# The copies of turned rows into mov go from ScalarE to VectorE, and one load goes from SyncE's queue to ScalarE's

**Profile.** The page is one execution under the profiler, slowest core; times in us unless marked ns, Lnnn a source line. Parts: engine busy times, 40 slices in busy tenths (PEclk is TensorE's granted clock), DMA queues, the critical chain, the costliest instruction groups (busy, mean ns, idle before and its releaser), DMA issues.

```text
span 272.8 us, 6346 instructions
## 1 busy us (share of the span) xinstructions
PE 240.7 (88%) x2282; PEld 219.6 (80%) x2282; DVE 164.2 (60%) x558; ACT 185.6 (68%) x562; POOL 185.2 (68%) x176
## 2 busy tenths in 40 slices
PE   4599994996579998999499999995999899959996
PEld 1244664996579997999499999895999898959995
DVE  3999999899994299483655491736154917270000
ACT  5766467960589657894486759954895699458903
POOL 5777877777787788777777877778777777720000
PEclk9999997999999999999979999999799999997999
DMA  5988788952510110101001111011101010200000
GB/s 147 398 227 191 179 177 236 365 209 50 171 12 14 20 25 11 15 16 29 12 14 17 27 14 14 13 32 13 14 12 32 12 14 10 33 5 1 0 17 1
DMA packets 19796, 19.10 MB, mean 70 GB/s; under 512 B 4810, under 2 KB 18134, under 8 KB 19261
## 3 DMA queue, kind: packets, MB, share of 16 engines
q1 hardware_dynamic: 13755, 12.13, 16.0%
q0 software_dynamic: 6016, 6.66, 10.8%
q10 hardware_dynamic: 2, 0.00, 0.0%
HBM read 13.32 MB, written 4.52 MB: 65 GB/s over the span
## 4 chain that ended last, share of the span: by engine, by line
POOL 50%; PE 18%; issue 16%; DMA 8%; DVE 4%; SPq 1%; ACT 1%; POOLq 1%
POOL rows L385 50%; PE tps L831 7%; PE tps L868 5%; DMA T<-udram,vidx 3%; PE zps L887 3%; DMA weights<-in_w 2%; DVE V L640 2%; DMA idx<-in_ids 2%; DVE V L646 2%; DMA rows<-in_tbl,idx 1%; PE tps L950 1%; PE mps L923 1%; PE tps L914 1%; PE mps L847 0%; PE wps L847 0%
## 5 line engine op out<-in xcount | busy, mean ns | idle before, releaser
L385 POOL DMA_INDIRECT rows<-in_tbl,idx x160 | 173.0, 1081 | 48.8 <-issue 48.5
L868 PE MATMUL tps<-mov,prod 128*121 128x108 f32 (+1 forms) x1024 | 100.9, 261 | 16.5 <-ACT mov L679 16.5
L868 PEld LDWEIGHTS tps<-mov,prod 128*121 128x121 f32 (+1 forms) x1024 | 99.5, 176 | 18.0 <-ACT mov L679 10.4
L679 ACT COPY mov<-emb 32x256 f32<-32x256 f32 (+1 forms) x128 | 50.4, 394 | 26.8 <-DVE emb L541 25.4
L887 PE MATMUL zps<-T,V 121*128 121x128 f32 (+1 forms) x480 | 55.8, 277 | 3.1 <-DVE V L646 2.3
L887 PEld LDWEIGHTS zps<-T,V 121*128 121x128 f32 (+1 forms) x480 | 54.3, 192 | 4.7 <-issue 4.7
L563 DVE TENSOR_TENSOR prod<-emb 128x480 f32<-128x480 f32 (+2 forms) x80 | 39.0, 520 | 0.0
L541 DVE STREAM_TRANSPOSE emb<-rows 128x416 f32<-128x416 f32 (+2 forms) x24 | 16.1, 672 | 28.9 <-DMA rows<-in_tbl,idx 28.9
L704 ACT COPY T<-tps 121x272 f32<-121x272 f32 x64 | 24.6, 385 | 5.1 <-PE tps L868 3.6
L571 DVE TENSOR_TENSOR prod<-emb 128x32 f32<-128x32 f32 (+3 forms) x192 | 26.5, 196 | 0.0
L708 ACT COPY T<-tps 64x224 f32<-64x224 f32 x64 | 21.6, 337 | 2.1 <-PE tps L868 0.6
(11 more groups left out here) (81 smaller groups left out, 219.1 us busy)
## 6 DMA issues: line engine op xcount, KB each, us to landing
udram<-scratch SPq DMA_DIRECT2D x22, 169.0 KB
rows<-in_tbl,idx POOLq DMA_INDIRECT x166, 2.5
weights<-in_w SPq DMA_DIRECT2D x2, 832.0 KB, 8.4
scratch<-in_pids SPq DMA_DIRECT2D x1, 1152.0 KB, 6.1
top<-in_top SPq DMA_DIRECT2D x1, 1028.0 KB, 7.0
dense<-in_dense SPq DMA_DIRECT2D x1, 770.0 KB, 10.7
V<-in_picked SPq DMA_DIRECT2D x1, 768.0 KB, 8.5
small<-in_small SPq DMA_DIRECT2D x1, 657.5 KB, 10.7
```

The lines of the kernel that those rows point to most:

```text
L385: nc.gpsimd.indirect_dma_start(out=rows[par][:, f * K:(f + 1) * K], out_offset=None, in_=tables[FIELDS[f]], in_offset=bass.IndirectOffsetO ...
L679: last = nc.scalar.copy(mov[h][g * K:(g + 1) * K, :, g, 1 + f0:1 + f1], emb[par][g * K:(g + 1) * K, h * U_HALF:(h + 1) * U_HALF, f0:f1])
L868: last = nc.tensor.matmul(tps[bk][0:RN[c], v * w:(v + 1) * w], prod[h][:, u, R0[c]:R0[c] + RN[c]], mov[h][:, u, :, M0[c]:M0[c] + MN[c]], s ...
```

**Old kernel.**

- time, median of 3 runs (lowest to highest): 274.07 us (272.07 to 276.21)
- the profiled execution's own time: 274.68 us
- its span: 272.8 us
- busy: PE, PEld: 240.7 us (88%), 219.6 us (80%)
- busy: DVE: 164.2 us (60%)
- busy: ACT: 185.6 us (68%)
- busy: POOL: 185.2 us (68%)
- the chain that ended last: POOL, PE, issue, DMA: 50%, 18%, 16%, 8%
- DVE busy tenths in 40 slices of the span: 3999999899994299483655491736154917270000

**Task.**

```python
e = stack([tbl_f[ids[:, f]] for f in range(26)], axis=1)       # 1024 x 26 x 32
x1 = einsum('bik,bjk,hij->bhk', e, e, W1) + b1                 # h: 128
x2 = einsum('bik,bjk,hij->bhk', x1, e, W2) + b2
z = sum(concatenate([x1, x2], axis=1), axis=-1)                # 1024 x 256
h = concatenate([z, dense_ctx], axis=1)                        # 1024 x 272
h = maximum(h @ W_top1 + b_top1, 0)                            # 512
h = maximum(h @ W_top2 + b_top2, 0)                            # 256
y = h @ W_top3                                                 # 1024 x 1
```

**Change tried.** Four things are changed. VectorE makes all copies of `emb` into `mov`: those of the first 13 fields after the first group's products, the rest ahead of the last group's products. ScalarE makes none. The ids of the later tiles for the one-hot matrices are loaded by ScalarE's queue ahead of `rest(0)`, so SyncE's queue no longer waits for `v_ready`. Before `make_t(0)`, TensorE waits until ScalarE has copied out all banks of the preparation, which it used to learn through `mov_ready`.

```diff
@@ SyncE
-            sp.wait_ge(v_ready, 2)
-            sp.dma_start(ids_late, io["pids1"].to_broadcast([P, IDS[1]])).then_inc(late_loaded, 16)
@@ VectorE
+            def fill_mov(it, par, h, first):
+                if first:
+                    dve.wait_ge(turned[par][0], it + 1)
+                    dve.wait_ge(half_used[h], 2 * it + (par + 1))
+                else:
+                    dve.wait_ge(emb_ready[par], it + 2)
+                f0, f1 = (0, HALF) if first else (HALF, ECOLS)
+                for g in range(FOUR):
+                    last = nc.vector.tensor_copy(mov[h][g * K:(g + 1) * K, :, g, 1 + f0:1 + f1],
+                                                 emb[par][g * K:(g + 1) * K, h * U_HALF:(h + 1) * U_HALF, f0:f1])
+                if not first:
+                    last.then_inc(mov_ready[h], 1)
@@ tile (first_tile the same)
                     for h in range(2):
+                        if g == len(GROUPS) - 1:
+                            fill_mov(it, par, h, False)
                         products(it, par, g, h)
+                        if g == 0:
+                            fill_mov(it, par, h, True)
@@ ScalarE (fill_mov with nc.scalar.copy is gone)
-            def rest(n, following):
-                for h in range(2):
-                    fill_mov(*following, h, True)
+            def rest(n):
                 take_z(n)
                 take_h1(n)
-                fill_mov(*following, 0, False)
                 take_h2(n)
-                fill_mov(*following, 1, False)
...
-            act.wait_ge(preset, 1)
-            for h in range(2):
-                fill_mov(0, 0, h, True)
-                fill_mov(0, 0, h, False)
             take_t(0, 0)
...
-            rest(0, (0, 1))
+            act.wait_ge(v_ready, 2)
+            act.dma_start(ids_late, io["pids1"].to_broadcast([P, IDS[1]])).then_inc(late_loaded, 16)
+            rest(0)
@@ TensorE
             pick(1)
+            pe.wait_ge(pre_free, PRE)
             make_t(0)
```

More of the change, by code:

```diff
@@ L613, in first_tile @@
                 for h in range(2):
+                    if group == len(GROUPS) - 1:
+                        fill_mov(0, par, h, False)
                     products(0, par, group, h)
+                    if group == 0:
+                        fill_mov(0, par, h, True)
             dve.wait_ge(first_gathered, 16 * NPICK)
@@ L669, in _ @@
         def _(act):
[L670 to L682, removed]
             def take_t(n, par, before=None):
@@ L798, in _ @@
                     take_t(2 * it + (par + 1), 1 - par, 2 * it + par)
-                    rest(2 * it + (par + 1), (it + 1, par))
+                    rest(2 * it + (par + 1))
             take_t(TILES - 1, 1, TILES - 2)
```

**Forecast.** The prediction took GpSimd's row gathers to bound the kernel: 274.07 us, less 0.9 us in the last tile, plus 2.4 us of gathers slowed by copies, gives 275.6 us; it predicted 275.5 us, range 270.5 to 283 us.

**Effect.** Run time went up by 4.1%.

The changed kernel takes 288.36 us (median of 4 executions, 285.21 to 291.57) against 274.96 us for the kernel before (4 executions, 272.07 to 276.21). The ratio is 1.041, with a 95% interval from 1.031 to 1.051: it is slower.

What follows compares the result with a forecast made beforehand.

Steps and rivals of the forecast that it cites:

- The end is set by the gathers: GpSimd's 160 row gathers of 1.08 us each, waiting only for their own issue, set the end; last rows land at 242.16 us.
- The copies cost 0.27 us each on VectorE, 35 us in all: VectorE's 128 copies of 32x208 or 32x256: about 0.27 us each, 35 us in all, some 4.3 us a tile.
- The first two tiles move back by about 4 us, and this is absorbed before the last tile: In the first 80 us copies delay two tiles by some 4 us each; later tiles, starting when gathers land, absorb it.
- Copies slow the gathers by 2.4 us: In the six later tiles, 96 VectorE copies cost the gathers 0.025 us each on average, adding 2.4 us.
- The last tile gets 0.9 us shorter: Last tile: first matmul about 0.7 us later, but ScalarE begins emptying banks near 245.6 instead of 246.55 us, saving about 0.9 us.
- Loading the later ids by the other queue moves nothing: Loading the later tiles' ids by the other queue moves nothing that the gathers wait for.
- The upper end of the range, 283 us,: Clearly slower case: half of the six later tiles' copies cost 0.2 us each, near 283 us; slower by over 2%: chance 0.24.

**Why the prediction was wrong.**

The main cause, outright: in the changed kernel one gather of GpSimd takes 13.6 us instead of 1.2 us, because VectorE then works on the buffer V in a row of 24 operations with two SBUF inputs each, and the gather doesn't get in between them. With a wait between these operations, and all else as changed, the kernel took 278.2 us beside 276.4 us for the kernel before (ratio 1.003, 0.998 to 1.008); with one 0.41 us operation put ahead of them it took 275.0 us beside 275.6 us. Unaltered it took 288.4 and, repeated, 286.1 us. All later gathers stand behind that one on GpSimd, and they bound the end: the last turn came at 256.15 instead of 242.16 us.

- *The end is set by the gathers.* Right. Of the 15.0 us between the two profiled spans, 12.4 us arose in that one gather and came through to the end undiminished, 200 us later.
- *The copies cost 0.27 us each on VectorE, 35 us in all.* Right: 0.286 us, 36.6 us. With 112 of the 128 on VectorE and only the first tile's on ScalarE, the kernel took 276.7 us beside 276.4 us.
- *The first two tiles move back by about 4 us, and this is absorbed before the last tile.* This is the step that failed. The work on V moved from 51.76 to 55.10 us, near the size named. But the prediction weighed only how long the delay was, and not what the delayed operations would now run beside: they met the gathers at a moment at which one of them didn't get in for 13.6 us, and that was not absorbed. That VectorE no longer had to wait for rows of V within the row isn't enough to explain it: in the kernel before the last 20 of the 24 operations had no pause either, and with the kernel before merely delayed to 55.35 us all 24 had none, and the gathers got in both times. Without that one long wait the delay is indeed absorbed: 275.0 us with the whole change and the row begun at 55.72 us.
- *Copies slow the gathers by 2.4 us.* The form of the risk was right (VectorE's work holds GpSimd's gathers up), its place wrong. Apart from the long one and its counterpart the gathers were busy 184.7 - 13.6 = 171.1 us after and 173.0 - 1.2 = 171.8 us before. With all copies on VectorE and no long wait their sum was 169.7 us in one profiled execution and 175.1 us in another, so a cost of 2.4 us can't be told from this spread. The cost that counted came from operations that were in the kernel all along. The part of the timeline that the risk was read from could have pointed to them: beside the gather of 1.17 us, from 163.88 to 165.05 us, ran not only a copy but also the end of an operation with two SBUF inputs, so it doesn't show that the copy held the gather up:

```profile
163.24 0.81 DVE L563 TENSOR_TENSOR prod<-emb 128x256 f32<-128x256 f32 x2
163.88 1.17 POOL L385 DMA_INDIRECT rows<-in_tbl,idx  x1 [0.30 <-issue]
163.98 0.25 DVE L546 COPY rows<-prow 128x192 f32 x1
```

- *The last tile gets 0.9 us shorter.* Wrong in sign. From the last turn to the first matmul it was 2.27 us before and 3.27 us after, 1.0 us more where 0.7 was forecast; and ScalarE began to empty the banks 4.61 us behind the turn instead of 4.39 us, not 0.9 us sooner. It was free, but the first bank was full only 1.34 us after the first matmul (260.76 against 259.42 us). The forecast left some 0.5 us for that: the first matmul near 244.43 + 0.7 = 245.1 us, the first copy near 245.6 us.
- *Loading the later ids by the other queue moves nothing.* Right: with this part alone 277.7 us beside 276.4 us, ratio 1.002 (0.997 to 1.007).
- *The upper end of the range, 283 us,* was worked out from many small delays by copies; one long wait wasn't among the ways considered, and the result lies 5 us above it.

What stays open: which distance in time between a gather's start and VectorE's operations shuts the gather out. With the work on V begun at 55.10 us (changed kernel) there was a long wait and at 55.72 us (one operation ahead) none, but with the kernel before delayed to 55.35 us, and no gap in the row, the gathers took 0.94 to 1.24 us. Nor does the gather's place in the row tell: the gather that waited 13.59 us started 0.96 us after the start of the row, and one that took 1.16 us, in the kernel with one operation ahead, 0.95 us after it (56.67 against 55.72 us). It is thus shown that shifting or breaking the row removes the wait, and not what rule picks the moment, nor what in GpSimd's gather has to wait.

**What to carry to other kernels.**

When GpSimd issues the gathers that bound a kernel, look at every long row of VectorE operations with two SBUF inputs that a change moves onto them, even if the change adds nothing to that row. A wait on the operation before, put between the operations of the row, cost this kernel about 0.1 us each (5.83 against 4.90 us for eight) and let the gathers in. Before judging such a change by its time, repeat it with the row shifted by a fraction of a microsecond: here 0.6 us decided 11 us (286.1 against 275.0 us). And look at several executions: one in ten of the changed kernel, at 278.16 us, showed no loss.

**What the runs showed of the hardware.**

A gather on GpSimd can be shut out for a whole row of VectorE operations, not only for the one that runs when it starts. In three profiled executions, two of the changed kernel and one of the kernel before with only the load moved, a gather took 13.59, 13.58 and 14.49 us beside 24 two-input operations of up to 0.70 us each, the 128x512 ones spaced 0.60 us apart, and ended 0.90 to 0.91 us after the start of the first operation behind the row, a reduce with its input in PSUM. The Trainium skill, page "SBUF — State Buffer", section "Who interferes with whom", states that a VectorE instruction with two SBUF inputs contends with a GpSimd instruction that reads SBUF, since its second input comes through the shared read interface; the traces agree in which operations hold the gather up, as a comparison of 2.28 us with one input in PSUM, from 52.90 us on, ran beside a gather that took 0.94 us, from 53.57 us on. Section "SBUF: two separate sides" of that page says that whichever starts first gets the ports for the whole instruction. If each operation took them anew in its turn, a gather would get in after one operation, about 0.6 us by the spacing here; the measured 13.6 us go beyond that. "Who interferes with whom" also reports a probe in which `tensor_tensor` did not stall a DMA issued by GpSimd. Here it did, and the measurement decides: 13.59 us beside `tensor_tensor` alone. Whether the gather's reading of its indices from SBUF makes the difference isn't shown.

The wait is a matter of time, not of the program alone: in the kernel with only the load moved VectorE has the same operations in the same order as in the kernel before, and one of its 11 executions took 289.26 us with a wait of 14.49 us, the others 274.31 to 282.59 us.

Where the long wait is taken away, the 50 us of copies taken off ScalarE still buy little or nothing, as the gathers bound the end: the last one starts at 238.27 us in the changed kernel with one operation ahead of the row, and at 239.42 us in the kernel before. TensorE loses time and makes it good. In the tables of stretches (start and end, length, then busy us of PE, PEld, DVE, ACT and POOL, granted clock, DMA share, GB/s), the kernel before:

```profile
70.00:130.00 60.00, 54.14 (x583) 52.90 (x583) 40.74 (x149) 43.17 (x138) 47.10 (x42) 1.00 0.15 28
130.00:240.00 110.00, 101.69 (x993) 99.41 (x991) 56.61 (x239) 81.59 (x264) 85.58 (x81) 0.97 0.12 18
```

The changed kernel with one operation ahead of the row:

```profile
70.00:130.00 60.00, 47.81 (x472) 47.11 (x473) 45.49 (x157) 22.30 (x77) 46.30 (x46) 0.86 0.17 36
130.00:240.00 110.00, 110.00 (x1125) 108.18 (x1123) 85.27 (x347) 62.95 (x219) 86.18 (x79) 1.00 0.13 19
```

From 70 to 130 us TensorE idles for 12.2 us instead of 5.9 us and the granted clock averages 0.86 instead of 1.00; after that it works without a pause until 240 us and makes the backlog good, without getting ahead of the gathers.
